# Down projection of tiles 4 to 31 moved into the recurrence, with 32-column high matmuls, 1 - z and the logits' copy on ScalarE

## The chip, the cores and the metric

The kernel runs on one core of a Trainium2 chip. The metric is the device time of one execution in microseconds, as the median of several executions. Inside the core, TensorE (PE) does the matmuls, VectorE (DVE) and ScalarE (ACT) do the elementwise work, GpSimd (POOL) and SyncE (SP) here mostly issue transfers. Each engine works through its own instructions in order; they meet only at semaphores.

## What is computed

4096 tokens (16 sequences of 256 steps) of 256 numbers go through two layers. The first is a gated feed-forward layer whose values are rounded to a 16-bit grid (`act_qdq`), so that the whole tensor's maximum has to be known before each rounding. The second is a gated recurrence over the 256 steps, whose states choose and feed 2 of 8 experts.

```python
# layer 0, after the conditioning has made x: rounding, then
o = act_qdq(gate * up)
return o @ lpbq_dequant(w_down).T          # the down projection
# x = x + that

# layer 1, the recurrence
z = jax.nn.sigmoid(xzt + h @ U_z + vz)
r = jax.nn.sigmoid(xrt + h @ U_r + vr)
hh = jnp.tanh(xht + r * h @ U + vh)
h_new = (1.0 - z) * h + z * hh
# then logits = h @ gate_w, top 2 of 8 experts, each with a capacity, gelu, projection
# x = x + that
```

## The kernel before

The tokens are ordered by step, so a tile of 128 tokens is 8 steps of the 16 sequences; there are 32 tiles (NT) and 8 blocks of 512 tokens (NB). Six stages run one after the other, with a barrier between them: `stage_logits`, `stage_gate_up`, `stage_down`, `stage_gru`, `stage_route`, `stage_experts`.

Numbers that need more than f16 are carried as two f16 parts, high and low, and a product is three matmuls (high by high, low weight by high, high weight by low).

`stage_down` works on all 8 blocks. For each, ScalarE scales R to integers (`qo`, L635), VectorE splits them into `qh` (L741) and `ql` (L743), TensorE does 36 matmuls of 512 columns (L715), VectorE adds the input x (`x1`, L752), ScalarE and VectorE split x1 into `x1h` and `x1l` (L648, L757), TensorE transposes x1 back (L704), and ScalarE copies the rows (L641), which SP sends to the output. Beside that GpSimd loads and splits the recurrence's weights (L668 to L692); these lie inside R, in a part that is free once three blocks are done. TensorE also multiplies the conditioning (24 small matmuls, L726).

`stage_gru` runs the 256 steps. The gates' sums lie in PSUM, a bank per gate and tile parity. `share_of_x` (L839) adds what x contributes to a tile, 48 matmuls of 128 columns: for tile 0 ahead of the loop, for tile c+1 between the recurrence's own matmuls of tile c. `recurrence` (L848 for the high part, L854 for the low) does 8 high matmuls of 16 columns, then what `between` says, then waits for the low part and does 4 low ones. A step calls it four times: gate R with the `gain` part of the state, Z with the whole state h, C with r times h, and R of the next step with the `kept` part. `beside(first, count)` places 7 matmuls of `share_of_x` in a step (steps 1 to 7 of a tile); in step 0 it places `finished_tile`, which transposes the previous tile's states (L862) and makes the expert logits (L867).

ScalarE does the sigmoid of R (L932), that of Z (L934) and the tanh (L943) of each step, and one copy of a finished tile's rows in steps 2 to 5 (L923). VectorE does 13 operations a step: rhh, rh, rhl, zc = 1 - z (L1004), kepth, kept, keptl, gainh, gain, gainl, hh, Hf, hl; after these stands one small operation of the routing in steps 3 to 7 (`after_tile`), the first of which is the copy of the logits out of PSUM (L969). The sequence is written by hand; no scheduler moves it.

SP waits in the recurrence for each tile's rows and stores them into `state_rows`; at the stage's start it loads the 2 MB table `iota`.

Of the kernel before, what the change touches and what calls it, by code (L numbers as in the profile page):

```python
# [16 lines left out]
F32 = mybir.dt.float32  # L17
F16 = mybir.dt.float16
# [527 lines left out]
SHARED = 3 * BLK  # L546


def gru_operands(keep):

    def view(o, start, shape, dt=F32):

        width = int(np.prod(shape)) // (2 if dt is F16 else 1)
        assert start + width <= SHARED
        flat = keep["R"][:, o, start:start + width]
        names = " ".join("abcd"[:len(shape)])
        return (flat.bitcast(F16) if dt is F16 else flat).rearrange(f"p ({names}) -> p {names}", **dict(zip("abcd", shape)))

    weight = (GATES, K, D)
    keep["raw"] = [view(n, 0, weight) for n in range(2)]  # L560
    keep["cond_w"] = view(2, 0, weight)
    keep["wh"], keep["wl"] = (view(o, 0, (2,) + weight, F16) for o in (3, 4))
    share = (GATES * K, BATCH)
    keep["vf"], keep["vh"], keep["vl"] = view(5, 0, share), view(5, 96, share, F16), view(5, 144, share, F16)
    keep["idsc"], keep["condT"], keep["bias"] = view(5, 192, (P,), F16), view(5, 256, (K, BATCH)), view(5, 288, (GATES * K,))
    keep["gwraw"], keep["gwh"], keep["gwl"] = view(5, 296, (K, E)), view(5, 312, (K, E), F16), view(5, 320, (K, E), F16)


def stage_down(nc, a, keep):
# [3 lines left out]
    raw, cond_w, wh, wl, condT, bias, gwraw, gwh, gwl, idsc, vf, vh, vl = (  # L573
        keep[n] for n in ("raw", "cond_w", "wh", "wl", "condT", "bias", "gwraw", "gwh", "gwl", "idsc", "vf", "vh", "vl"))
    x1h, x1l, wTh, wTl, scal, R, cst = (keep[n] for n in ("x0h", "x0l", "wTh", "wTl", "scal", "R", "cst"))
    D0 = 2 * K * F
    with ExitStack() as ctx:
        s = Space(nc, ctx, "dn")
        xin = [s.sb(f"xin{i}", [P, K, BLK], F32) for i in range(2)]
        qo = [s.sb(f"qo{i}", [P, FO, BLK], I16) for i in range(2)]  # L580
# [7 lines left out]
        d_g, d_c, g_hi, g_scaled, g_lo, bias_sc, v_mm, v_done = (
            s.sem(n) for n in ("d_g", "d_c", "g_hi", "g_scaled", "g_lo", "bias_sc", "v_mm", "v_done"))
        d_x = [s.sem(f"d_x{i}") for i in range(2)]  # L590
        d_out, d_dummy, stored = keep["d_out"], s.sem("d_dummy"), s.sem("stored")
# [15 lines left out]

        with nc.Block() as block:  # L608
            @block.sync
            def _(sp):  # L610
                xT = a["xT"].rearrange("(k p) n -> p k n", p=P)
                sp.sem_inc(stored, 1)
                for t in range(CT):
                    for k in range(K):
                        sp.dma_start(a["out"][N + t * P:N + (t + 1) * P, k * P:(k + 1) * P], cst[:, 0:P]).then_inc(d_dummy, 16)
                for par in range(2):
                    sp.dma_start(xin[par][:], xT[:, :, par * BLK:(par + 1) * BLK]).then_inc(d_x[par], 16)

                def one(j, par):
                    sp.wait_ge(rows_done, j + 2)  # L620
                    sp.dma_start(a["out"][bass.ds(j * BLK, BLK), :].rearrange("(c p) n -> p c n", p=P), rows[:]).then_inc(d_out, 16)
                    if before(j, 2):
                        sp.wait_ge(x1_done, j + 1)
                        sp.dma_start(xin[par][:], xT[:, :, bass.ds((j + 2) * BLK, BLK)]).then_inc(d_x[par], 16)
                    if before(j, 1):
                        sp.wait_ge(d_out, 16 * j + 16)
                        sp.sem_inc(stored, 1)
                blocks(sp, one)
                sp.wait_ge(d_dummy, 16 * K * CT)

            @block.scalar
            def _(act):
                def integers(j, par):
                    act.wait_ge(ql_done, j + 1)
                    act.activation(qo[par][:], R[:, :, bass.ds(j * BLK, BLK)], ACT.Copy, scale=column(scal, S_CO)).then_inc(qo_done, 1)  # L635
# [8 lines left out]
                def one(j, par):
                    if before(j, 2):
                        integers(j + 2, par)
                    act.wait_ge(x1_done, j + 1)
                    act.activation(x1h[:, :, bass.ds(j * BLK, BLK)], x1[par][:], ACT.Copy, scale=SC).then_inc(hi_done, 1)  # L648
                    if isinstance(j, int) and j == NB - 2:

                        act.wait_ge(v_mm, 1)
                        act.wait_ge(bias_sc, 1)
                        for n in range(GATES * K):
                            act.activation(vf[:, n], ps_v[:, n * BATCH:(n + 1) * BATCH], ACT.Identity, scale=SC,
                                           bias=bias[:, n:n + 1]).then_inc(v_done, 1)
                    if not isinstance(j, int) or j > 0:
                        rows_out(j - 1)

                act.sem_inc(rows_done, 1)
                integers(0, 0)  # L660
                integers(1, 1)
                blocks(act, one)
                rows_out(NB - 1)
# [805 lines left out]
```

## Time and profile before

| | us |
|---|---|
| median of 3 runs (lowest, highest) | 1446.31 (1446.01, 1447.47) |
| the profiled execution's own time | 1447.68 |
| its span in the profile | 1445.9 |
| stage_down, 287.45 to 378.57 | 91.1 |
| stage_gru, first gate R to last, 383.5 to 953.9 | 570.4 |
| from there to the experts' dense work at 1003.5 | 49.6 |
| the experts, 1003.5 to the end | 442.4 |

Every time below is one of the profiled execution, counted from the span's start. Times of single instructions overlap in the records: a matmul's record reaches from its start until its result is written, so the pace of a row of them is read from how much longer a record of more of them is. The granted clock of TensorE is given as a share of 2.4 GHz: 1.00 is 2.4 GHz, 0.50 is 1.2 GHz.

### The profile page before, as it was taken

The numbers are of one execution on the slowest core, as the hardware profiler recorded it, in microseconds if no ns is written. First come the engines' busy times: TensorE is split into PE (matmuls) and PEld (weight loads), VectorE is DVE, ScalarE is ACT, GpSimd is POOL, SyncE is SP. The second block draws the span as 40 slices with busy tenths as digits, with TensorE's granted clock in tenths as the row PEclk, the third lists the DMA queues.
The fourth block names the chain that finished last, engine by engine and source line by source line (L and its number), as shares of the span: only waits on it lengthen the run. The fifth ranks groups of instructions, "written<-read, shape, count | busy, mean of one in ns | idle before, by whom it ended". The sixth has DMA issues, their size and how long they took to land. (4 is left out here: it accounts for less than half of the span.)

```text
span 1445.9 us, 45112 instructions
## 1 busy us (share of the span) xinstructions
PE 1331.0 (92%) x18961; PEld 980.5 (68%) x18961; DVE 1086.0 (75%) x4430; ACT 549.3 (38%) x1408; POOL 254.9 (18%) x194
## 2 busy tenths in 40 slices
PE   6799998088799999999999999975999999999996
PEld 3344443044688888888888888862767767767766
DVE  7567999947488888888888888874666666666662
ACT  0357847344223223323223333321444444444442
POOL 0000000046000000000000000005255355355423
PEclk9899999589755555555555555556999999999998
DMA  6000000053300000000000000034145365255213
GB/s 211 1 1 0 1 0 1 4 157 117 121 11 11 11 11 11 11 11 11 11 11 11 11 11 11 11 100 134 22 114 110 42 114 110 41 114 111 41 19 37
DMA packets 50969, 68.29 MB, mean 47 GB/s; under 512 B 9072, under 2 KB 40976, under 8 KB 50512
## 3 DMA queue, kind: packets, MB, share of 16 engines
q0 software_dynamic: 16176, 23.70, 10.4%
q1 hardware_dynamic: 32752, 39.38, 8.5%
q8 instruction: 148, 2.42, 0.7%
q10 hardware_dynamic: 1840, 2.36, 0.5%
q14 instruction: 53, 0.43, 0.1%
HBM read 44.97 MB, written 20.45 MB: 45 GB/s over the span
## 5 line engine op out<-in xcount | busy, mean ns | idle before, releaser
L1262 PE MATMUL ex_ps_f<-all_shared,all_ewh_fc 128*128 128x512 f16 (+1 forms) x768 | 206.7, 346 | 0.5 <-DVE all_shared L1335 0.5
L1207 POOL DMA_INDIRECT ex_got<-state_rows,all_gidx x80 | 86.7, 1083 | 638.9 <-POOLq L1058 614.9
L839 PE MATMUL gru_ps_g<-all_x0h,ffn_R 128*128 128x128 f16 x768 | 194.3, 273 | 4.1 <-PEq L608 4.1
L346 PE MATMUL gu_ps_p<-all_x0h,all_shared 128*128 128x512 f16 x576 | 173.4, 383 | 6.9 <-DVE all_x0l L448 6.9
L1277 PE MATMUL ex_ps_y<-all_ewh_pj,ex_Gl 128*128 128x256 f16 x640 | 174.4, 273 | 0.0
L1277 PE MATMUL ex_ps_y<-all_ewh_pj,ex_Gh 128*128 128x256 f16 x640 | 174.4, 273 | 0.0
L1277 PE MATMUL ex_ps_y<-all_ewl_pj,ex_Gh 128*128 128x256 f16 x640 | 174.4, 273 | 0.0
L1218 POOL DMA_INDIRECT out_dram<-ex_y,all_sidx x80 | 124.6, 1557 | 222.3 <-ACT ex_y L1319 220.1
L1306 ACT ACTIVATE ex_gel<-ex_ps_f,all_fcb 128x512 f32<-128x512 f32 (+1 forms) x192 | 118.0, 615 | 115.5 <-PE ex_ps_f L1262 115.5
L932 ACT ACTIVATE gru_r<-gru_ps_g 128x32 f32<-128x32 f32 x256 | 50.5, 197 | 241.4 <-PE gru_ps_g L854 241.4
L1262 PE MATMUL ex_ps_f<-all_shared,all_ewl_fc 128*128 128x512 f16 (+1 forms) x384 | 133.0, 346 | 0.0
L1359 DVE SCALAR_TENSOR_TENSOR ex_Gl<-ex_gel,ex_Gh 128x512 f16<-128x512 f32 (+1 forms) x192 | 115.8, 603 | 6.6
L1262 PEld LDWEIGHTS ex_ps_f<-all_shared,all_ewh_fc 128*128 128x128 f16 x768 | 75.6, 98 | 58.7 <-issue 1.9
L346 PE MATMUL gu_ps_p<-all_x0l,all_shared 128*128 128x512 f16 x288 | 110.2, 383 | 0.0
L346 PEld LDWEIGHTS gu_ps_p<-all_x0h,all_shared 128*128 128x128 f16 x576 | 56.7, 99 | 76.1 <-DVE all_x0l L448 7.1
L839 PE MATMUL gru_ps_g<-all_x0l,ffn_R 128*128 128x128 f16 x384 | 105.5, 275 | 0.0
L715 PE MATMUL dn_ps_d<-dn_qh,all_shared 128*128 128x512 f16 x192 | 58.5, 387 | 48.3 <-DVE dn_ql L743 48.3
L1357 DVE TENSOR_SCALAR ex_Gh<-ex_gel 128x512 f16<-128x512 f32 (+1 forms) x192 | 74.6, 389 | 37.5 <-ACT ex_gel L1306 28.4
L1319 ACT ACTIVATE ex_y<-ex_y,ex_got 128x256 f32<-128x256 f32 x80 | 40.6, 508 | 154.9 <-DVE ex_y L1369 154.9
L848 PE MATMUL gru_ps_g<-gru_rhh,ffn_R 128*128 128x16 f16 x2048 | 98.0, 177 | 0.7
L1369 DVE SCALAR_TENSOR_TENSOR ex_y<-ex_ps_y,all_pjb 128x256 f32<-128x256 f32 x80 | 33.7, 422 | 86.4 <-PE ex_ps_y L1277 86.4
L848 PE MATMUL gru_ps_g<-gru_kepth,ffn_R 128*128 128x16 f16 x2040 | 97.2, 177 | 0.3
(197 smaller groups left out, 3208.7 us busy)
## 6 DMA issues: line engine op xcount, KB each, us to landing
all_wst_fc<-in_c_fc_dram SPq DMA_DIRECT2D x8, 1024.0 KB, 6.5
all_wst_pj<-in_c_proj_dram SPq DMA_DIRECT2D x8, 1024.0 KB, 10.6
state_rows<-gru_rows SPq DMA_DIRECT2D x33, 128.0 KB, 1.7
lg_xin<-in_xT_dram SPq DMA_DIRECT2D x8, 512.0 KB, 6.9
dn_xin<-in_xT_dram SPq DMA_DIRECT2D x8, 512.0 KB, 4.3
out_dram<-dn_rows SPq DMA_DIRECT2D x8, 512.0 KB, 3.1
all_shared<-in_iota_dram SPq DMA_DIRECT2D x1, 2048.0 KB, 7.9
out_dram<-all_cst SPq DMA_DIRECT2D x20, 64.0 KB, 1.7
```

What stands on the lines that cost most here:

```text
L346: ins = pe.matmul(ps[bank][:], w, x, start=(n == 0), stop=(n == 3 * K - 1))
L715: ins = pe.matmul(ps_d[par][m][:], w, x, start=(n == 0), stop=(n == 3 * FO - 1))
L839: pe.matmul(o, w, x, start=(m == 0 and j == 0), stop=True, skip_group_check=True)
L848: pe.matmul(outs[m], w[:, 0, g, k, m * P:(m + 1) * P], high(k), start=False, stop=True, skip_group_check=True)
L932: act.activation(r[:], gate(R_, par, st), ACT.Sigmoid, scale=INV2).then_inc(r_done, 1)
L1207: pool.indirect_dma_start(out=got[p][:, t], out_offset=None, in_=table, in_offset=bass.IndirectOffsetOnAxis(ap=gidx[:, n:n + 1], axis=0))\
L1218: pool.indirect_dma_start(out=out, out_offset=bass.IndirectOffsetOnAxis(ap=sidx[:, n:n + 1], axis=0), in_=y[n % RY][:], in_offset=None, co ...
L1262: ins = pe.matmul(ps_f[u % RFC][:, 0:nt * P], w, x, start=(n == 0), stop=(n == 3 * K - 1))
L1277: ins = pe.matmul(ps_y[t % 2][:, 0:D], x[gb][:, k, cs], w[p][1][:, k], start=(n == 0), stop=(n == 3 * HM - 1))
L1306: act.activation(gel[u % RG][:, 0:w], ps_f[u % RFC][:, 0:w], ACT.Gelu, scale=INV2, bias=fcb[:, e * HM + m:e * HM + m + 1]).then_inc(gel_do ...
L1357: dve.tensor_scalar(Gh[gb][:, m, 0:w], gel[u % RG][:, 0:w], SC, None, ALU.mult).then_inc(g_hi, 1)
L1359: dve.scalar_tensor_tensor(out=Gl[gb][:, m, 0:w], in0=gel[u % RG][:, 0:w], scalar=SC, in1=Gh[gb][:, m, 0:w], op0=ALU.mult, op1=ALU.subtrac ...
```

## The change

It does five things.

- `stage_down` now handles only block 0 (tiles 0 to 3), in two halves of the inner dimension, and the recurrence's operands get memory of their own. Their loads are issued by SP instead of GpSimd; their splits are done by ScalarE and VectorE instead of GpSimd. The conditioning's 24 matmuls stand ahead of the down projection.
- Tiles 4 to 31 are projected inside `stage_gru`. In tile c, ScalarE and VectorE make the integers and their parts for tile c+4, TensorE does the 36 matmuls of tile c+3 (128 columns each, 6 per step in steps 2 to 7), and x1, its parts, its transposes and its rows are made for tile c+2.
- The high matmuls of `recurrence` read their 16 columns twice (32 columns) and write the second copy into the unused half of the bank.
- zc is made by ScalarE as a sigmoid with the sign of its scale turned, ahead of z; `after_tile`'s operations stand ahead of gainh instead of after hl; the logits' copy is one of ScalarE.
- SP stores and loads tile by tile, sends the 20 small stores of a constant into the output's spare rows here, and loads `iota` near the end.

```diff
 def stage_down(nc, a, keep):
...
             @block.sync
             def _(sp):
...
+                for g in range(GATES):
+                    sp.dma_start(cond_w[:, g], a["C_gru"][g].rearrange("(k p) n -> p k n", p=P)).then_inc(d_c, 16)
+                sp.dma_start(xin[:], a["xT"].rearrange("(k p) n -> p k n", p=P)[:, :, 0:BLK]).then_inc(d_x, 16)
+                sp.wait_ge(qo_done, HALVES)
+                for n, name in enumerate(("U_gru", "W_gru")):
+                    for g in range(GATES):
+                        sp.dma_start(raw[n][:, g], a[name][g].rearrange("(k p) n -> p k n", p=P)).then_inc(d_g[n], 16)
...
 def stage_gru(nc, a, keep):
...
                 def recurrence(g, par, step, high, low, low_ready, between=lambda: None):
...
+                    twice = psg[g][par][:].rearrange("p (a c) -> p a c", a=2)
+                    wide = [P, 2, BATCH]
                     for m in range(K):
+                        both = twice[:, :, m * P + step * BATCH:m * P + (step + 1) * BATCH]
                         for k in range(K):
                             for w in (wh, wl):
-                                pe.matmul(outs[m], w[:, 0, g, k, m * P:(m + 1) * P], high(k), start=False, stop=True,
-                                          skip_group_check=True)
+                                pe.matmul(both, w[:, 0, g, k, m * P:(m + 1) * P], high(k).unsqueeze(1).to_broadcast(wide),
+                                          start=False, stop=True, skip_group_check=True)
...
+                def down(n, first, count):
+
+                    i, par = n - LEAD, n % 2
+                    for d in range(first, first + count):
+                        m, k, part = d // (3 * FO), d % (3 * FO) // 3, d % 3
+                        w0 = D0 + k * D + m * P
+                        w, x = pair_products(wTh[:, w0:w0 + P], wTl[:, w0:w0 + P], qh[par][:, k], ql[par][:, k])[part]
+                        if d == 0:
+                            pe.wait_ge(x1_done, K * i)
+                            pe.wait_ge(ql_done, THIRDS * (i + 1))
+                        ins = pe.matmul(ps_d[m], w, x, start=(d == 0), stop=True, skip_group_check=True)
+                        if d == 3 * FO * K - 1:
+                            ins.then_inc(down_mm, 1)
...
+                backs = [(4, 6), (5, 2)]
...
+                                if st >= 2 and first < 6 and LEAD <= c + 3 < NT:
+                                    down(c + 3, 6 * (st - 2) + first, count)
+                                if (st, first) in backs and LEAD <= c + 2 < NT:
+                                    x_back(c + 2, backs.index((st, first)))
...
                             act.wait_ge(z_mm, t + 1)
-                            act.activation(z[:], gate(Z_, par, st), ACT.Sigmoid, scale=INV2).then_inc(z_done, 1)
-                            if 2 <= st < 6:
-                                if st == 2:
+                            act.activation(zc[:], gate(Z_, par, st), ACT.Sigmoid, scale=-INV2).then_inc(zc_done, 1)
+                            act.activation(z[:], gate(Z_, par, st), ACT.Sigmoid, scale=INV2)
+                            if 6 <= st < 6 + K and LEAD <= c + 2 < NT:
+                                x_rows(c + 2, st - 6)
...
                             act.activation(th[:], gate(C_, par, st), ACT.Tanh, scale=INV2).then_inc(t_done, 1)
...
+                            if st == 1 and LEAD <= c + 2 < NT:
+                                x_high(c + 2)
+                            if st == 1 and c > 0:
+                                logits(c)
+                            if 2 <= st < 5 and c + 4 < NT:
+                                integers(c + 4, st - 2)
+                            if st >= 5 and c + 4 < NT:
+                                high(c + 4, st - 5)
...
-                            dve.wait_ge(z_done, t + 1)
-                            dve.tensor_scalar(zc[:], z[:], -1.0, 1.0, ALU.mult, ALU.add).then_inc(dv, 1)
-                            dve.wait_ge(dv, 5 * t + 2)
+                            dve.wait_ge(zc_done, t + 1)
...
+                            if st < K and LEAD <= c + 2 < NT:
+                                x1_part(c + 2, st)
+                            if st in after_tile and c > 0:
+                                after_tile[st](c)
...
+                            if 2 <= st < 2 + K and LEAD <= c + 2 < NT:
+                                x_low(c + 2, st - 2)
+                            if st >= 5 and c + 4 < NT:
+                                low(c + 4, st - 5)
```

How TensorE's instructions stand in a step of a middle tile, from the gain part's matmuls to those of r times h (gru_gainh is the high gain part, gru_ps_g a gate's bank). Before:

```order
L848 MATMUL gru_ps_g<-gru_gainh,ffn_R 128x16 [waits gru_gain_hi]
L848 MATMUL gru_ps_g<-gru_gainh,ffn_R 128x16 x7
L839 MATMUL gru_ps_g<-all_x0l,ffn_R 128x128
L854 MATMUL gru_ps_g<-gru_gainl,ffn_R 128x16 [waits gru_gain_lo]
L854 MATMUL gru_ps_g<-gru_gainl,ffn_R 128x16 x3
L848 MATMUL gru_ps_g<-gru_hh,ffn_R 128x16 [waits gru_h_hi]
```

and the same place in step 5 of a tile after the change (gru_ps_d is the down projection's bank; the high matmuls alternate between the two weight parts, and repeats are left out):

```order
L806 MATMUL gru_ps_g<-gru_gainh,gw_wl 128x2x16
L794 MATMUL gru_ps_g<-all_x0h,gw_wl 128x128
L826 MATMUL gru_ps_d<-gru_qh,all_shared 128x128
L812 MATMUL gru_ps_g<-gru_gainl,gw_wh 128x16 [waits gru_gain_lo]
L812 MATMUL gru_ps_g<-gru_gainl,gw_wh 128x16 x3
L806 MATMUL gru_ps_g<-gru_hh,gw_wh 128x2x16 [waits gru_h_hi]
...
L794 MATMUL gru_ps_g<-gw_vl,gw_idsc 128x128
L826 MATMUL gru_ps_d<-gru_ql,all_shared 128x128
L826 MATMUL gru_ps_d<-gru_qh,all_shared 128x128
L835 MATMUL gru_ps_t<-all_cst,gru_x 128x128
L806 MATMUL gru_ps_g<-gru_rhh,gw_wh 128x2x16 [waits gru_rh_hi]
```

Each place that held one matmul of x's share now holds one of the down projection behind it, the place ahead of r times h holds four, and once per tile there is a transpose of x1 there too.

VectorE, from kepth to the end of a step and into the next. Before:

```order
L1001 TENSOR_TENSOR gru_rhl<-gru_rh,gru_rhh 128x32 [waits gru_dv]
L1004 TENSOR_SCALAR gru_zc<-gru_z 128x32 [waits gru_z_done]
L1006 TENSOR_TENSOR gru_kepth<-gru_zc,gru_Hf 128x32 [waits gru_dv]
L1007 TENSOR_TENSOR gru_kept<-gru_zc,gru_Hf 128x32
L1009 TENSOR_TENSOR gru_keptl<-gru_kept,gru_kepth 128x32 [waits gru_dv]
L1013 SCALAR_TENSOR_TENSOR gru_gainh<-gru_z,gru_th 128x32 [waits gru_t_done]
```

After, at the turn from step 7 to step 0, where an extra operation stands both after hl and ahead of gainh:

```order
L1073 TENSOR_TENSOR gru_hl<-gru_Hf,gru_hh 128x2x16 [waits gru_dv]
L1036 TENSOR_TENSOR gru_ql<-gru_qo,gru_qh 128x256 [waits gru_qh_done]
L1047 TENSOR_TENSOR gru_rhh<-gru_r,gru_Hf 128x32 [waits gru_r_done]
L1048 TENSOR_TENSOR gru_rh<-gru_r,gru_Hf 128x32
L1050 TENSOR_TENSOR gru_rhl<-gru_rh,gru_rhh 128x32 [waits gru_dv]
L1053 TENSOR_TENSOR gru_kepth<-gru_zc,gru_Hf 128x32 [waits gru_zc_done]
L1054 TENSOR_TENSOR gru_kept<-gru_zc,gru_Hf 128x32
L1056 TENSOR_TENSOR gru_keptl<-gru_kept,gru_kepth 128x32 [waits gru_dv]
L1024 SCALAR_TENSOR_TENSOR gru_x<-gru_ps_d,all_scal,gru_xin 128x128 [waits gru_down_mm,gru_xt_mm,gru_d_xin0]
L1065 SCALAR_TENSOR_TENSOR gru_gainh<-gru_z,gru_th 128x32 [waits gru_t_done]
```

zc is gone from this engine; the wait for z became a wait for ScalarE's zc; one wider operation stands in at most two places of a step.

## Rows read from the trace of the kernel before

**Rows 1.** Busy time by stage: stretch, length, each engine (instructions), PEclk, DMA share, GB/s

```profile
287.45:378.57 91.12, 74.30 (x376) 38.24 (x377) 50.51 (x40) 39.51 (x38) 41.07 (x25) 0.93 0.40 129
389.10:936.00 546.90, 546.90 (x13513) 480.77 (x13514) 476.78 (x3358) 165.20 (x856) 0.00 (x0) 0.50 0.04 11
```

**Rows 2.** One step at 2.4 GHz, in time: start, us, engine, line, out<-in

```profile
386.80 0.20 ACT L943 ACTIVATE gru_th<-gru_ps_g 128x32 f32<-128x32 f32 x1 [0.47 <-PE gru_ps_g L854]
387.03 0.19 DVE L1013 SCALAR_TENSOR_TENSOR gru_gainh<-gru_z,gru_th 128x32 f16<-128x32 f32 x1
387.36 0.19 DVE L1016 TENSOR_TENSOR gru_gainl<-gru_gain,gru_gainh 128x32 f16<-128x32 f32 x1
387.61 0.26 PE L854 MATMUL gru_ps_g<-gru_gainl,ffn_R 128*128 128x16 f16 x4
387.79 0.19 DVE L1021 TENSOR_TENSOR gru_hl<-gru_Hf,gru_hh 128x32 f16<-128x32 f32 x1
387.90 0.20 ACT L932 ACTIVATE gru_r<-gru_ps_g 128x32 f32<-128x32 f32 x1 [0.91 <-PE gru_ps_g L854]
388.13 0.19 DVE L998 TENSOR_TENSOR gru_rhh<-gru_r,gru_Hf 128x32 f16<-128x32 f32 x1 [0.15 <-ACT gru_r L932]
388.33 0.20 ACT L934 ACTIVATE gru_z<-gru_ps_g 128x32 f32<-128x32 f32 x1 [0.23 <-PE gru_ps_g L854]
388.38 0.36 PE L848 MATMUL gru_ps_g<-gru_rhh,ffn_R 128*128 128x16 f16 x8
388.46 0.19 DVE L1001 TENSOR_TENSOR gru_rhl<-gru_rh,gru_rhh 128x32 f16<-128x32 f32 x1
388.57 0.17 DVE L1004 TENSOR_SCALAR gru_zc<-gru_z 128x32 f32<-128x32 f32 x1
389.01 0.20 ACT L943 ACTIVATE gru_th<-gru_ps_g 128x32 f32<-128x32 f32 x1 [0.31 <-PE gru_ps_g L854]
389.11 0.19 DVE L1009 TENSOR_TENSOR gru_keptl<-gru_kept,gru_kepth 128x32 f16<-128x32 f32 x1
```

**Rows 3.** All gate R activations: count, ns min/median/max, first and last start

```profile
L932 ACT ACTIVATE gru_r<-gru_ps_g x256: 197/197/198, 383.5 to 953.9; 128x32 f32<-128x32 f32 x128
```

**Rows 4.** The granted clock at the recurrence's start; columns as in rows 1

```profile
378.57:382.00 3.43, 3.40 (x33) 3.43 (x34) 0.43 (x6) 0.00 (x0) 0.00 (x0) 0.50 1.08 342
384.00:386.00 2.00, 2.00 (x59) 1.76 (x60) 1.68 (x13) 0.39 (x2) 0.00 (x0) 1.00 0.71 295
388.00:390.00 2.00, 2.00 (x53) 1.64 (x50) 1.70 (x13) 0.66 (x4) 0.00 (x0) 0.78 0.00 0
```

**Rows 5.** stage_down in time: start, us, queue or engine, line, out<-in, count

```profile
287.45 10.79 SPq L615 DMA_DIRECT2D out_dram<-all_cst  x20
294.00 0.63 PE L715 MATMUL dn_ps_d<-dn_ql,all_shared 128*128 128x512 f16 x1
294.43 1.06 PE L715 MATMUL dn_ps_d<-dn_qh,all_shared 128*128 128x512 f16 x2
350.03 2.75 PE L726 MATMUL dn_ps_v<-ffn_R 128*128 128x16 f32 x24
358.45 0.59 PE L715 MATMUL dn_ps_d<-dn_qh,all_shared 128*128 128x512 f16 x2
358.88 0.38 PE L715 MATMUL dn_ps_d<-dn_ql,all_shared 128*128 128x512 f16 x1
360.39 1.04 PE L704 MATMUL dn_ps_t<-all_cst,dn_x 128*128 128x128 f32 x8
371.30 1.06 ACT L648 ACTIVATE all_x0h<-dn_x 128x1024 f16<-128x1024 f32 x1 [6.25 <-DVE dn_x L752]
```

**Rows 6.** DVE operations of stage_down by line: count, duration ns min/median/max

```profile
L743 DVE TENSOR_TENSOR dn_ql<-dn_qo,dn_qh x8: 1757/1759/1759, 291.4 to 355.6; 128x3072 f16<-128x3072 int16 x8
L752 DVE SCALAR_TENSOR_TENSOR dn_x<-dn_ps_d,all_scal,dn_xin x16: 740/743/751, 303.0 to 370.5; 128x512 f32<-128x512 f32 x16
```

**Rows 7.** DMA issues: out<-in, queue, count, KB each, median us to landing

```profile
ffn_R<-in_C_gru_dram POOLq DMA_DIRECT2D x3, 256.0 KB, 3.3
```

More of the change, by code:

```diff
@@ L545 @@
 GATES = 3
[L546 to L557, printed above, removed]
-    weight = (GATES, K, D)
[L560 to L566, printed above, removed]
+LEAD = BLK // P
@@ L586, in stage_down @@
         ps_t = [s.ps(f"t{i}", [P, 2, D]) for i in range(2)]
         ps_v = s.ps("v", [P, BLK])
[L588 to L591, printed above, removed]
+        d_g = [s.sem(f"d_g{n}") for n in range(2)]
+        d_x, d_c, d_out = s.sem("d_x"), s.sem("d_c"), keep["d_out"]
@@ L604, in before, with half @@
-        def before(j, n):
-            return not isinstance(j, int) or j + n < NB
+        def half(h):
+            return slice(h * OS, (h + 1) * OS)
         with nc.Block() as block:
@@ L610, in _ @@
             def _(sp):
[L611 to L627, printed above, removed]
@@ L644, in one @@
[L644 to L657, printed above, removed]
@@ L659, in _ @@
[L659 to L663, printed above, removed]
+                for h in range(HALVES):
+                    act.activation(qo[:, half(h)], R[:, half(h), 0:BLK], ACT.Copy, scale=column(scal, S_CO)).then_inc(qo_done, 1)
+                act.wait_ge(v_mm, 1)
+                act.wait_ge(bias_sc, 1)
+                for n in range(GATES * K):
+                    act.activation(vf[:, n], ps_v[:, n * BATCH:(n + 1) * BATCH], ACT.Identity, scale=SC,
+                                   bias=bias[:, n:n + 1]).then_inc(v_done, 1)
@@ new lines, in _ @@
+                for n in range(2):
+                    act.wait_ge(d_g[n], 16 * GATES)
+                    act.activation(wh[:, n], raw[n], ACT.Copy, scale=SC).then_inc(g_hi, 1)
+                act.wait_ge(x1_done, K)
+                act.activation(x1h[:, :, 0:BLK], x1[:], ACT.Copy, scale=SC).then_inc(hi_done, 1)
+                act.wait_ge(tr, 1)
+                for h in range(2):
+                    r = act.activation(rows[:, 2 * h:2 * h + 2], ps_t[h][:], ACT.Copy)
+                r.then_inc(rows_done, 1)
@@ L730, in _ @@
-                pe.sem_inc(mm, 1)
-                pe.sem_inc(tr, 1)
-                blocks(pe, one)
-                rows_back(NB - 1, (NB - 1) % 2)
+                        if h == HALVES - 1:
+                            ins.then_inc(mm, 1)
+                pe.wait_ge(x1_done, K)
+                for c in range(LEAD):
+                    for k in range(K):
+                        ins = pe.transpose(ps_t[c // 2][:, c % 2, k * P:(k + 1) * P], x1[:, k, c * P:(c + 1) * P],
+                                           cst[:, C_ID:C_ID + P])
@@ L761, in _ @@
-                dve.sem_inc(ql_done, 2)
-                split(0, 0)
-                blocks(dve, one)
-                dve.wait_ge(lo_done, NB)
+                for h in range(HALVES):
+                    dve.wait_ge(qo_done, h + 1)
+                    dve.tensor_copy(qh[:, half(h)], qo[:, half(h)]).then_inc(qh_done, 1)
+                    dve.wait_ge(qh_done, h + 1)
+                    dve.tensor_tensor(ql[:, half(h)], qo[:, half(h)], qh[:, half(h)], ALU.subtract).then_inc(ql_done, 1)
+                dve.wait_ge(v_done, GATES * K)
@@ L818, in _ @@
+                for p in range(2):
+                    sp.wait_ge(d_xout[p], 16 * (REST // 2))
+                sp.wait_ge(keep["d_out"], 16)
+                sp.wait_ge(d_dummy, 16 * K * CT)
                 sp.wait_ge(row_done, NT + 2)
[L820 removed]
+                sp.dma_start(table[NT * P:(NT + 1) * P, 0:2 * D], rows[0][:].bitcast(U16)).then_inc(d_tab[0], 16)
             @block.tensor
@@ L1132, in _ @@
                        .then_inc(ones_ready, 1)
-                dve.wait_ge(keep["d_tab"], 16 * (NT + 1))
+                for p in range(2):
+                    dve.wait_ge(keep["d_tab"][p], 16 * (NT // 2 + 1 - p))
                 dve.wait_ge(inverted, 1)
```

326 lines of the change are left out of this document (183 added, 143 removed).

## The prediction

> **What bounds the kernel now.** I read the busy time by stage first. TensorE is busy for all of the 546.9 us of the recurrence, but at 0.50 of its clock, and `stage_down` takes 91.1 us ahead of it [rows 1]. "Busy" overlaps in the records, so the second view is one step in time. At 2.4 GHz the tanh starts at 386.80 and again at 389.01: a step is 2.21 us [rows 2]. Over all 256 steps, mostly at 1.2 GHz, the gate R activations lie (953.9 - 383.5) / 255 = 2.237 us apart [rows 3]. Half the clock costs 1%, so the matmuls don't set the step. A chain does, which I count from gainh's start at 387.03: gainl +0.33, its matmuls +0.58, the sigmoid of R +0.87, rhh +1.10, its high matmuls +1.35, rhl +1.43, the tanh +1.98, and 0.23 later the next gainh (r to rhh takes 0.23 too), +2.21 [rows 2]. What stands in TensorE's gaps is free as long as it ends before those points.
>
> The third view is the granted clock at the recurrence's start. It is 0.50 while `share_of_x` of tile 0 runs without a gap, 1.00 at 384 to 386, 0.78 over 388 to 390, and 0.50 for the rest [rows 1, 4]. So TensorE rose after a gapless stretch and fell again in the recurrence, which did not keep it up.
>
> **Term 1, stage_down shrinks.** It is 91.1 us now [rows 1]. Afterwards its path is, from its start:
> - six loads issued by SP at 10.79 / 20 = 0.54 us each (3.2 us), the last landing 3.3 us later [rows 5, 7]: 6.5 us. The first half's integers and splits are ready sooner (L743 takes 1.76 us for a whole block, half that here [rows 6]).
> - 24 conditioning matmuls, 2.75 us at 2.4 GHz [rows 5]; TensorE has been idle for 40 us and is low, so I take twice that less the last record's tail, 5.2 us; 2.7 is the lower end. Now 11.7.
> - 36 matmuls of 512 columns. Their pace is 1.06 - 0.63 = 0.43 us at 1.2 GHz and 0.59 - 0.38 = 0.215 at 2.4 [rows 5]. I take 12 low and 24 high: 5.2 + 5.2 = 10.4 (all high 7.7, all low 15.5). Now 22.1.
> - the second x1 operation 0.74 [rows 6], x1h 1.06 [rows 5], two row copies like it 1.06, then the barrier, about 1.2 by the end of the stage now. Now 26.2.
> The splits of the weights (two ScalarE operations of 1,536 elements, six VectorE ones of 512 at about 0.7 us) are hidden under the 36 matmuls, if their 1.5 MB land by about +15 us. The saving is 91.1 - 26.2 = 65 us, with bounds of 60 and 70.
>
> **Term 2, the recurrence at 2.4 GHz.** The paces there are (0.36 - 0.26) / 4 = 25 ns for a small matmul [rows 2] and 0.215 / 4 = 54 ns for 128 columns [rows 5]. In steps 2 to 7 of 28 tiles each place holds twice as many wide matmuls:
> - gain: 0.25 + 8 x 0.025 + 2 x 0.054 = 0.56, the low part may start at 0.58.
> - h: 0.68 + 0.20 + 0.11 = 0.99, hl (+0.76) plus 0.25 is 1.01.
> - ahead of r times h: 1.11 + 4 x 0.054 = 1.33 against 1.35.
> - r times h: 1.35 + 0.20 + 0.11 = 1.66 against rhl's 1.68.
> All fit, by 20 ns, so the 1,008 new matmuls cost nothing; an error of 10 ns in 168 steps gives 2 us. The transpose of x1 in step 5 (8 in 1.04 us, 0.11 each [rows 5]) does not fit: 28 x 0.11 = 3 us. The one in step 4 stands behind the kept part, where TensorE is some 0.2 us ahead.
>
> **The 32-column matmuls.** No row has this shape. From one side, 128 columns take 54 ns, so 32 need a quarter, less than the 25 ns pace of the 16-column ones: nothing. From the other, a second read could cost a second pace, 8 x 25 ns twice on the chain, 0.4 us a step, 102 us in all. I take nothing, since the pace is that of 128 columns at 512 too and follows the columns. The Trainium skill (TensorE: Matmul & The Clock Gate, section "Wait — 56ns, not 53.3ns?") has a floor of about 25 ns between matmuls however few the columns; the 25 ns above agrees.
>
> **VectorE and ScalarE.** Dropping zc moves kepth 0.21 earlier (zc starts 388.57, and keptl 389.11 was only 0.13 ahead of gainh at 389.24). So 0.23 us is free ahead of gainh, and as much between hl (387.79, the engine is free at 387.90) and rhh at 388.13 [rows 2]. The new operations: x1 of 128 elements from PSUM, between 0.19 us for 32 and 0.74 for 512 [rows 2, 6], about 0.11 more than a small one, so 0.22 of the engine; the low split of 256 elements, (1.76 - 0.19) / 3,040 per element [rows 2, 6], again 0.22. They fit narrowly. Removing zc gives no gain by itself, as gainh waits for the tanh. ScalarE's zc starts when z does now (388.33) and ends before 388.57. Its integers of 256 elements (about 0.4 us) follow the tanh, 0.9 us ahead of the next r. SP has one wait per tile and no one near behind it; the 20 small stores and `iota` have many us of cover. The logits' copy ahead of the last rows costs 0.2 us at the end.
>
> **The sum.** From first to last gate R: 255 x 2.204 = 562.0, plus 3.1 and 1.7 = 566.8 against 570.4: -3.6. With -64.7 for the stage and +0.2 for the end it is -68.1: a span of 1377.8. The profiled execution took 1447.68 us for a span of 1445.9, 1.4 above the median, so I take the difference from the median: 1446.3 - 68.1 = **1378 us**.
>
> **Why the clock should be high.** At 1.2 GHz the pace is 107 ns for 128 columns (0.43 / 4 [rows 5]) and, I take it, 27 for the others. Steps 2 to 7 then hold 48 x 0.027 + 13 x 0.107 = 2.7 us of matmuls, more than the chain: TensorE runs gapless for 16 us per tile, as in the stretch that raised it [rows 4]. Whether it stays up at 2.4 GHz, where the same work is 1.9 us of 2.2, no row shows: the steps that lost the clock had 7 wide matmuls, dense stages 36 of 512 in a row. I take "stays", with the doubled columns in its favour.
>
> **Rivals.**
> 1. *It falls once per tile.* Steps 0 and 1 hold no down projection, and step 0 has only transposes and tiny matmuls. It falls there and the next steps run low until the gapless work raises it. Price: a step at 1.2 GHz takes 2.7 against 2.2, 0.48 more; one such step per tile is 28 x 0.48 = 13 us, two are 27, half of one 7. Time: 1391 (1385 to 1405). For it: the fall at 389 [rows 4]. Against: step 1 has doubled columns.
> The Trainium skill (TensorE: Matmul & The Clock Gate, Part 4) says that transposes don't count as work for the clock as matmuls do; by that rule step 0 would be near idle for it, and this rival would be the forecast. No run here shows it apart.
> 2. *VectorE is late.* If each of 7 extra operations per tile takes 0.1 us more than its gap, the chain is 28 x 0.7 = 20 us longer: 1398. It decides from 0.23 us of VectorE per operation.
> 3. *The clock stays at 1.2 GHz (slower).* Then TensorE is the bound in steps 2 to 7: 28 x 6 x 0.48 = 81 us, transposes 28 x 0.22 = 6. Without the 2.4 GHz gain of -8: 1446.3 + 87 - 65 + 0.2 = 1469. It decides where the low state lasts over about 80% of those steps. For it: 547 us at 0.50 [rows 1]. Against: those had gaps.
> 4. *The double read costs a pace* (the change doesn't do what it says): 1378 + 102 = 1480.
>
> **How the numbers follow.** Forecast 1378 (1370 to 1385): 0.56. Rival 1: 0.25. Rival 2: 0.10. Rival 3: 0.06. Rival 4: 0.03. The range 1369 to 1401 takes in the forecast, rival 1 and most of rival 2, about 0.9, and the 5 us either way of term 1. A measurement of this kernel tells about 0.2%, 3 us, from no change. Slower is rivals 3 and 4, 0.09; the same 0.01, for a rival 3 that holds only in part; faster 0.90.
>
> **What the profile would show.** Term 1: the first matmul of `share_of_x` at 314 +- 5. Term 2: gate R activations 2.20 us apart in steps 2 to 7, and 0.1 more in step 5; PEclk 0.9 or more over the recurrence. Rival 1: 0.50 in the steps after each tile's turn, those 2.7 us long. Rival 2: 2.3 us steps at a high clock, with VectorE's extra operation running into rhh or gainh. Rival 3: 2.7 us steps and 0.50 throughout. Rival 4: high matmuls 50 ns apart. I am wrong if the stage ends after 320, or if most steps are above 2.25 us.

## The result and the profile after

| | before | after |
|---|---|---|
| median of the runs | 1446.80 us (1446.01 to 1447.47, 4 runs) | 1381.45 us (1378.71 to 1383.62, 4 runs) |
| profiled execution: time, span | 1447.68 us, 1445.9 us | 1382.39 us, 1380.0 us |
| mean granted clock of the span | 0.764 | 0.940 |

The ratio is 0.9544 (95% interval 0.9526 to 0.9561): 65.4 us less, where 68 less were forecast. The predicted 1378 us is 3.4 us too low; the range of 1369 to 1401 holds the result.

The page shows the granted clock at full speed for nearly the whole recurrence (slices 10 to 25), where it was 0.50 before [rows 1]; in slice 26, the last 25 us of the recurrence, it falls. TensorE's busy share and the clock, in 40 slices of 34.5 us:

```profile
PE   6799999149999999999999999749999999999996
PEclk9899999669999999999999999659999999999998
```

Busy time by stretch, in the columns of [rows 1] (the engines stand in the order PE, PEld, which is TensorE's weight loads, DVE, ACT, POOL; then the clock): `stage_down`, first to last gate R activation, and a stretch inside it to which I come back:

```profile
287.45:313.00 25.55, 15.81 (x68) 9.81 (x68) 9.84 (x15) 8.77 (x13) 1.50 (x5) 0.69 0.36 115
318.39:887.13 568.74, 552.22 (x15119) 503.25 (x15115) 492.41 (x3410) 277.48 (x1431) 0.00 (x0) 0.96 0.09 29
409.28:412.70 3.42, 3.42 (x85) 3.20 (x82) 2.81 (x19) 1.99 (x11) 0.00 (x0) 0.51 0.15 43
```

All gate R activations, which answer to [rows 3]:

```profile
L953 ACT ACTIVATE gru_r<-gru_ps_g x256: 197/198/198, 318.4 to 887.2; 128x32 f32<-128x32 f32 x128
```

The first one comes 65.1 us sooner than before (383.5), and from the first to the last it is 568.7 us instead of 570.4. From the last one to the end of the span it is 492.8 instead of 492.0. So of the 65.9 us that the span lost, 65.1 lie ahead of the recurrence, 1.7 in it, and 0.8 are given back behind it. No run takes the shortened stage apart: what it saved is read from these times alone.

The shortened stage in time (it starts at 287.2), which answers to [rows 4, 5]:

```profile
295.02 5.30 PE L648 MATMUL dn_ps_v<-gw_condT,gw_cond_w 128*128 128x16 f32 x24 [46.66 <-DMA gw_cond_w<-in_C_gru_dram]
300.16 1.01 PE L658 MATMUL dn_ps_d<-dn_qh,all_shared 128*128 128x512 f16 x2
303.52 0.38 PE L658 MATMUL dn_ps_d<-dn_ql,all_shared 128*128 128x512 f16 x1
303.74 0.59 PE L658 MATMUL dn_ps_d<-dn_qh,all_shared 128*128 128x512 f16 x2
309.77 0.75 DVE L689 SCALAR_TENSOR_TENSOR dn_x<-dn_ps_d,all_scal,dn_xin 128x512 f32<-128x512 f32 x1 [1.11 <-PE dn_ps_d L658]
310.56 1.06 ACT L623 ACTIVATE all_x0h<-dn_x 128x1024 f16<-128x1024 f32 x1 [6.36 <-DVE dn_x L689]
311.71 1.08 ACT L626 ACTIVATE gw_rows<-dn_ps_t 128x512 f32<-128x512 f32 x2
313.65 0.22 PE L794 MATMUL gru_ps_g<-all_x0h,gw_wh 128*128 128x128 f16 x1 [1.98 <-PEq L594]
```

The steps of the prediction stand here one below the other: the conditioning waits for the DMA of C_gru until 295.02 and takes 5.30 us at the low clock; the down projection changes from 1.01 us for two matmuls to 0.59 when the clock rises at 303.5; then x1, its high part, the row copies and the barrier. The first matmul of `share_of_x` is at 313.65, 26.4 us after the stage's start.

A step of the recurrence with the down projection in it, from gate R of step 5 of tile 11, which answers to [rows 2]:

```profile
525.45 0.18 PE L806 MATMUL gru_ps_g<-gru_hh,gw_wh 128*128 128x32 f16 x1
525.48 0.18 PE L806 MATMUL gru_ps_g<-gru_hh,gw_wl 128*128 128x32 f16 x1
...
525.63 0.20 ACT L953 ACTIVATE gru_r<-gru_ps_g 128x32 f32<-128x32 f32 x1 [0.51 <-PE gru_ps_g L812]
...
525.86 0.19 DVE L1047 TENSOR_TENSOR gru_rhh<-gru_r,gru_Hf 128x32 f16<-128x32 f32 x1
...
526.04 0.22 PE L826 MATMUL gru_ps_d<-gru_qh,all_shared 128*128 128x128 f16 x1
526.06 0.20 ACT L955 ACTIVATE gru_zc<-gru_ps_g 128x32 f32<-128x32 f32 x1 [0.23 <-PE gru_ps_g L812]
526.10 0.28 PE L835 MATMUL gru_ps_t<-all_cst,gru_x 128*128 128x128 f32 x1
526.15 0.19 ACT L956 ACTIVATE gru_z<-gru_ps_g 128x32 f32<-128x32 f32 x1
...
526.21 0.18 PE L806 MATMUL gru_ps_g<-gru_rhh,gw_wh 128*128 128x32 f16 x1
```

The 32-column matmuls start 25 ns apart, the pace of the 16-column ones before. rhh begins 0.23 us after r, and its matmuls 0.35 us after that, where [rows 2] show 0.25 (388.13 to 388.38): the transpose of x1 (L835) stands in front of them. Over all tiles the median distance from one gate R to the next is 2.23 and 2.22 us in steps 0 and 1, 2.20 in steps 2, 3, 4, 6 and 7, and 2.28 in step 5.

The clock did fall, nine times. Eight times it is at 0.50 for 3.4 us, at the turn of every fourth tile or so: the third stretch above is the one at 409.3. The ninth fall, at 873.5, lasts beyond the recurrence's end. Gate R activations around the one at 409.3:

```profile
407.11 0.20 ACT L953 ACTIVATE gru_r<-gru_ps_g 128x32 f32<-128x32 f32 x1 [0.60 <-PE gru_ps_g L812]
409.35 0.20 ACT L953 ACTIVATE gru_r<-gru_ps_g 128x32 f32<-128x32 f32 x1 [0.94 <-PE gru_ps_g L812]
411.70 0.20 ACT L953 ACTIVATE gru_r<-gru_ps_g 128x32 f32<-128x32 f32 x1 [0.38 <-PE gru_ps_g L812]
414.19 0.20 ACT L953 ACTIVATE gru_r<-gru_ps_g 128x32 f32<-128x32 f32 x1 [0.51 <-PE gru_ps_g L812]
```

The steps take 2.35 (step 1) and 2.49 us (step 2) instead of 2.22 and 2.20, 0.4 us for the fall. Over the whole recurrence the mean of step 1 is 0.025 us above its median and that of step 2 0.072, so the falls cost 32 x 0.097 = 3.1 us, an estimate from these means.

### The profile page after: what moved, and what is told of

Its sections match the earlier page's. It is cut to its first block and busy times, and to the rows that moved or that the text cites. A ratio compares the mean times of both kernels' runs of the same rounds, so it can differ in the third digit from the quotient of the medians.

```text
span 1380.0 us, 46862 instructions
## 1 busy us (share of the span) xinstructions
PE 1255.9 (91%) x19717; PEld 955.6 (69%) x19717; DVE 1040.5 (75%) x4313; ACT 624.2 (45%) x1923; POOL 215.9 (16%) x174
## 5 line engine op out<-in xcount | busy, mean ns | idle before, releaser
L826 PE MATMUL gru_ps_d<-gru_qh,all_shared 128*128 128x128 f16 x672 | 148.4, 221 | 0.0
L806 PE MATMUL gru_ps_g<-gru_gainh,gw_wh 128*128 128x32 f16 x1024 | 87.2, 180 | 15.9 <-DVE gru_gainh L1065 5.6
L806 PE MATMUL gru_ps_g<-gru_rhh,gw_wh 128*128 128x32 f16 x1024 | 87.7, 180 | 0.7
L806 PEld LDWEIGHTS gru_ps_g<-gru_gainh,gw_wh 128*128 128x128 f16 x1024 | 62.4, 96 | 36.7 <-DVE gru_gainh L1065 8.0
L794 PE MATMUL gru_ps_g<-all_x0h,gw_wh 128*128 128x128 f16 x384 | 85.0, 222 | 2.0 <-PEq L594 2.0
```

Of the source, the lines that this page charges most:

```text
L794: pe.matmul(o, w, x, start=(m == 0 and j == 0), stop=True, skip_group_check=True)
L806: pe.matmul(both, w[:, 0, g, k, m * P:(m + 1) * P], high(k).unsqueeze(1).to_broadcast(wide), start=False, stop=True, skip_group_check=True)
L826: ins = pe.matmul(ps_d[m], w, x, start=(d == 0), stop=True, skip_group_check=True)
```

## The experiments

The theory after the result: the doubled columns keep TensorE's clock up, so that a step stays at the chain's 2.20 us; what the recurrence lost against the forecast is in step 5 (the transpose), in steps 0 and 1, and in the falls of the clock at a tile's turn. The rivals to it: the columns are beside the point, and the down projection's matmuls alone hold the clock; the down projection costs time by itself; the falls cost nothing. Each ratio is to the kernel before on the same chip, where it took 1448.46 us beside the runs with changed columns, with 3 down matmuls and with 1 - z on VectorE, 1449.12 beside the changed kernel's repeat and the first three fillers, and 1449.05 beside the last two runs. "Low" is the time at 0.50 from the first gate R of the recurrence to its last but one (38.7 us in 9 stretches in the changed kernel's first profile).

**The changed kernel with 16-column high matmuls**

```diff
-    pe.matmul(both, w[...], high(k).unsqueeze(1).to_broadcast(wide), ...)
+    pe.matmul(outs[m], w[...], high(k), ...)
```

> The changed kernel with high matmuls of 16 columns again, everything else kept. Theory A (the doubled columns are what keeps TensorE's clock up): the clock falls at the turn of every tile, with its two steps without down projection, and may stay at 0.50 through the steps with it. A step at 0.50 with 13 wide matmuls takes 2.7 us instead of 2.2, so the time lies between 1381 + 28 x 0.48 = 1395 us (one such step per tile) and 1381 + 28 x 6 x 0.48 = 1462 us (all of them), and the granted clock over the recurrence between 0.5 and 0.8. Rival B (the 36 down matmuls per tile alone keep the clock up): 1381 us within 4 us, clock over the recurrence above 0.9.

Measured: 1422.97 us, ratio 0.9822 (0.979 to 0.9854). Busy time by stretch, first over many tiles, then of one step at the low clock:

```profile
330.00:600.00 270.00, 265.67 (x6723) 251.22 (x6721) 222.79 (x1509) 125.74 (x642) 0.00 (x0) 0.74 0.08 23
533.07:535.78 2.71, 2.71 (x67) 2.71 (x64) 1.85 (x14) 1.25 (x6) 0.00 (x0) 0.50 0.19 54
```

TensorE is no less busy than with 32 columns, but its clock is 0.74: about 340 us low in 29 stretches. In a low step TensorE has no gap for 2.71 us, just the prediction's 2.7. Steps 2 and 3 have that as their median, while steps 6 and 7, by then back at the high clock, have 2.20. The recurrence takes 609.7 us instead of 568.7: the doubled columns are worth 41 us there, with nothing computed from them. Without them TensorE, and no longer the chain, sets the time of steps 2 to 4 in most tiles.

**The kernel before with 32-column high matmuls**

```diff
+    twice = psg[g][par][:].rearrange("p (a c) -> p a c", a=2)
...
-    pe.matmul(outs[m], w[...], high(k), ...)
+    pe.matmul(both, w[...], high(k).unsqueeze(1).to_broadcast(wide), ...)
```

> The kernel before with 32-column high matmuls alone. Theory A: the clock of the recurrence goes from 0.50 to 0.8 or more, and as its steps are set by the chain, they go from 2.237 to about 2.21 us: 255 x 0.03 = 7 us less, 1439 to 1441 us, with high matmuls still 25 to 27 ns apart. Rival B (the columns don't hold the clock): clock 0.50, time 1446.8 within 1 us. Rival C (the second read costs a pace): steps of 2.6 us, 1550 us.

Measured: 1441.92 us, ratio 0.9948 (0.9927 to 0.9969). The same stretch as in [rows 1], and the gate R activations:

```profile
389.10:936.00 546.90, 546.90 (x13694) 450.95 (x13695) 479.68 (x3401) 167.38 (x868) 0.00 (x0) 0.93 0.04 12
```

```profile
L935 ACT ACTIVATE gru_r<-gru_ps_g x256: 197/197/198, 387.9 to 951.0; 128x32 f32<-128x32 f32 x128
```

The clock goes from 0.50 to 0.93 in this stretch by this edit alone, and the recurrence from 570.4 to 563.1 us. So the columns lift the clock without the down projection, and the second read costs no pace. The down projection lifts it too, but by much less: with 16 columns it takes the low time from 563 us (before) to 339 (the run above), with 32 from 84.5 (this run, 22 stretches) to 38.7. Whether it is the columns read or the second copy written that counts, no run separates. (In the profiled execution, at 1445.11 us the second slowest of seven, the first gate R came 4.4 us later than before, in a stage that the edit doesn't touch; the medians are 6.5 us apart, about what the recurrence lost.)

**The changed kernel with 3 of the 36 down matmuls of each tile**

```diff
     for d in range(first, first + count):
+        if d not in (0, 3 * FO * K // 2, 3 * FO * K - 1):
+            continue
```

> The changed kernel with 3 instead of 36 down matmuls per tile in the recurrence (it leaves the other 33 out, so x1 of tiles 4 to 31 is not computed); all waits, VectorE and ScalarE work stay. Theory A (at 2.4 GHz the down matmuls fit into TensorE's gaps): the steps without a fall of the clock stay at 2.20 us, and the time is 1381 us within 4. Rival D (they do cost, 20 ns or more in each of 168 steps): 1377 us or less. If the clock falls more often without them, the steps at 0.50 are 2.24 us and not 2.7, so even that costs at most 8 us.

Measured: 1377.9 us, ratio 0.9512 (0.9482 to 0.9542), beside 0.9541 (0.9524 to 0.9558) for the changed kernel run again as it is (1383.04 us). The totals don't decide between theory A and rival D; the steps do. The recurrence is 565.4 us. Step 5 has a median of 2.20 us instead of 2.28; steps 2, 3, 4, 6 and 7 are unchanged. So the 924 matmuls left out cost nothing in those steps at the high clock, but with them in the same place as the transpose, TensorE is 0.08 us late there: 28 x 0.08 = 2.2 us. Low are 61.6 us in 16 stretches, more than with them (38.5 in 9), at less cost: the mean of step 2 is 2.22 us instead of 2.28, as TensorE has less to do there when the clock is low. The down projection helps to hold the clock and is what makes a fall dear.

**The changed kernel run again**

> The changed kernel itself, as the reference for the other runs of this group: 1381 us within 4, with the clock at 0.50 for one short stretch in every fourth tile or so.

It is the reference for the group: recurrence 568.6 us, nine stretches, and per-step medians within 0.004 us of the first profile.

**1 - z back on VectorE**

```diff
-    act.activation(zc[:], gate(Z_, par, st), ACT.Sigmoid, scale=-INV2).then_inc(zc_done, 1)
-    act.activation(z[:], gate(Z_, par, st), ACT.Sigmoid, scale=INV2)
+    act.activation(z[:], gate(Z_, par, st), ACT.Sigmoid, scale=INV2).then_inc(zc_done, 1)
...
+    dve.tensor_scalar(zc[:], z[:], -1.0, 1.0, ALU.mult, ALU.add).then_inc(dv, 1)
```

> The changed kernel with 1 - z back on VectorE, ScalarE's second sigmoid gone, everything else kept. Theory (moving it freed the gap ahead of gainh that x1's parts and the routing's operations use): steps 0 and 1 get 0.2 us longer in 28 tiles, steps 4 to 7 0.06 to 0.1 in 31: 11 + 8 to 12 us, 1400 us within 5. Rival (there was room anyway): 1381 us within 3.

Measured: 1408.01 us, ratio 0.972 (0.969 to 0.9749), dearer than forecast. The recurrence is 26 us longer than the changed kernel's. ScalarE and VectorE around gainh in step 0, in the changed kernel:

```profile
515.55 0.19 DVE L1056 TENSOR_TENSOR gru_keptl<-gru_kept,gru_kepth 128x32 f16<-128x32 f32 x1
515.66 0.20 ACT L968 ACTIVATE gru_th<-gru_ps_g 128x32 f32<-128x32 f32 x1 [0.39 <-PE gru_ps_g L812]
515.67 0.35 DVE L1024 SCALAR_TENSOR_TENSOR gru_x<-gru_ps_d,all_scal,gru_xin 128x128 f32<-128x128 f32 x1
515.93 0.18 DVE L1065 SCALAR_TENSOR_TENSOR gru_gainh<-gru_z,gru_th 128x32 f16<-128x32 f32 x1
```

and with 1 - z on VectorE:

```profile
522.49 0.20 ACT L967 ACTIVATE gru_th<-gru_ps_g 128x32 f32<-128x32 f32 x1 [0.47 <-PE gru_ps_g L812]
522.60 0.19 DVE L1057 TENSOR_TENSOR gru_keptl<-gru_kept,gru_kepth 128x32 f16<-128x32 f32 x1
522.72 0.35 DVE L1023 SCALAR_TENSOR_TENSOR gru_x<-gru_ps_d,all_scal,gru_xin 128x128 f32<-128x128 f32 x1
522.99 0.18 DVE L1066 SCALAR_TENSOR_TENSOR gru_gainh<-gru_z,gru_th 128x32 f16<-128x32 f32 x1
```

gainh starts 0.27 us after the tanh in the first, against 0.23 in [rows 2], so x1's operation fits but for 0.04 us: that is why steps 0 and 1 are 0.02 to 0.03 longer. (In tiles 0 and 30 of the changed kernel, which have no such operation, step 0 takes 2.20.) In the second it starts 0.50 after it; the queue is a quarter of a microsecond late, 56 x 0.25 = 14 us. The rest is in the other steps (2.31 in steps 2 and 5, 2.25 to 2.26 in 4, 6 and 7) and in a clock that falls at every tile's turn (116 us low in 31 stretches), though TensorE's work is the same.

**Idle matmuls at the tile's turn** (the filler: 8 in step 0 and 6 in step 1, whose sums are never read)

```diff
 def beside(first, count):
+    for _ in range({0: {0: 2, 1: 2, 2: 2, 4: 1, 5: 1}, 1: {0: 1, 1: 1, 2: 2, 4: 1, 5: 1}}.get(st, {}).get(first, 0)):
+        pe.matmul(psg[Z_][1 - par][:, D:D + P], wh[:, 0, 0, 0, 0:P], x1h[:, 0, 0:P], ...)
```

> The changed kernel with 8 idle 128-column matmuls in step 0 and 6 in step 1 of each tile (their sum goes to the unused half of a gate's bank and is never read), in the places where the other steps have their down matmuls. Theory A (the clock falls at the turn because TensorE has too little to do there, and each fall costs 0.1 to 0.4 us in the next two or three steps): no stretch at 0.50 inside the recurrence ahead of the last tile, recurrence 4 us shorter, 0.3% faster than the changed kernel: 1377 us. Rival (the fall has another cause, or the filler is on the chain): falls stay, or steps 0 and 1 get longer, 1381 us or more.

Measured: 1383.0 us, ratio 0.9546 (0.9527 to 0.9565), no change in time, where 1377 was expected. Busy time by stretch:

```profile
330.00:600.00 270.00, 263.30 (x7475) 246.86 (x7474) 236.39 (x1631) 135.49 (x692) 0.00 (x0) 1.00 0.09 25
600.00:880.00 280.00, 272.02 (x7645) 253.25 (x7642) 242.82 (x1678) 133.95 (x700) 0.00 (x0) 0.98 0.10 31
```

The falls are gone but for two at the end (low 14.8 us), and the means of steps 1 and 2 fall to 2.217 and 2.203, some 3 us in all. They were given back in two places. The step ahead of each turn, from gate R of step 7 to gate R of step 0, went from 2.20 to 2.26:

```profile
514.55 0.19 DVE L1070 TENSOR_TENSOR gru_gainl<-gru_gain,gru_gainh 128x32 f16<-128x32 f32 x1
...
514.77 0.27 PE L863 MATMUL gru_ps_g<-all_x0h,gw_wh 128*128 128x128 f16 x2
514.88 0.25 PE L812 MATMUL gru_ps_g<-gru_gainl,gw_wh 128*128 128x16 f16 x4
...
515.16 0.20 ACT L955 ACTIVATE gru_r<-gru_ps_g 128x32 f32<-128x32 f32 x1 [0.66 <-PE gru_ps_g L812]
```

The pair of idle matmuls (L863) stands ahead of gainl's: these start 0.33 us after gainl's start, where [rows 2] have 0.25 (387.36 to 387.61). That is 31 x 0.06 = 1.9 us. The second place is one stall of about 1 us in step 3 of tile 30:

```profile
861.27 0.18 PE L806 MATMUL gru_ps_g<-gru_hh,gw_wl 128*128 128x32 f16 x1 [0.88 <-issue]
861.27 0.10 PEld L794 LDWEIGHTS gru_ps_g<-gw_vl,gw_idsc 128*128 128x128 f16 x1 [0.96 <-issue]
```

TensorE stands between two queued matmuls and waits for nothing that the profile shows. It is in the same step in this kernel and in the next two (1.7 and 1.4 us there), not in the changed kernel or in the last two; the kernel with 3 down matmuls per tile has one of 0.56 us in step 2 of tile 30, so the filler is not needed for it. In these three filler kernels the clock's first fall (860.7, 861.0 and 859.8) lies within 1 us of the stall's end. What it is, and which of the two leads to the other, stays open.

**The same filler as 14 f16 transposes**

```diff
-        pe.matmul(psg[Z_][1 - par][:, D:D + P], wh[:, 0, 0, 0, 0:P], x1h[:, 0, 0:P], ...)
+        pe.transpose(psg[Z_][1 - par][:, D:D + P // 2].bitcast(F16), x1h[:, 0, 0:P], idh)
```

> As the filler run, but with 14 f16 transposes of 128 columns in place of the 14 matmuls, at the same places. If transposes keep the clock up as matmuls of the same size do: as the filler run, no falls, 1377 us. If they don't count as work: the clock falls in every fourth tile as in the changed kernel, 1381 us.

Measured: 1383.64 us, ratio 0.9544 (0.9527 to 0.956). The stretches as above:

```profile
330.00:600.00 270.00, 263.27 (x7466) 246.70 (x7464) 236.41 (x1631) 135.77 (x691) 0.00 (x0) 1.00 0.08 25
600.00:880.00 280.00, 270.88 (x7604) 251.42 (x7602) 241.79 (x1669) 133.13 (x695) 0.00 (x0) 0.99 0.10 31
```

Low are 9.8 us in 2 stretches, against 14.8 with the matmuls. Here transposes held the clock up as matmuls did, so this run answers what the prediction's rival 1 left open. The time, as with the matmuls, missed the 1377 us. The Trainium skill (TensorE: Matmul & The Clock Gate, Part 4) says that a transpose does not count as busy for the clock in the same way; for f16 transposes of 128x128 among other matmuls this trace differs, and the measurement decides.

**The filler, and the second transpose of x1 behind slot 5**

```diff
-    backs = [(4, 6), (5, 2)]
+    backs = [(4, 6), (5, 6)]
```

> The filler run with the second transpose of x1 moved in step 5 from ahead of r times h's matmuls to behind the kept part's high ones. Theory (it was the one thing that did not fit into a gap, 0.08 us in each of 28 tiles): step 5 falls from 2.28 to 2.20, 2.3 us less than the filler run, 1375 us. Rival (the kept part has no room either): step 5 or step 6 stays above 2.25, 1377 us.

Measured: 1380.55 us, ratio 0.9522 (0.9506 to 0.9538), 2.5 us less than the filler run, where 2.3 less were expected; the 1375 us were missed, as the filler itself had gained nothing. Step 5 is 2.209 instead of 2.282.

**The transpose moved, without a filler** (the same edit to `backs`, on the changed kernel)

> The changed kernel with one edit: the second transpose of x1 stands ahead of slot 6 of step 5, behind slot 5, instead of ahead of slot 2, where it put step 5 at 2.28 us against 2.20 of its neighbours. Theory A, the 0.08 us are the place of this transpose, ahead of the matmuls that r times H feeds: step 5 at 2.20 to 2.21, 0.07 x 28 = 2.0 us less, 1380 to 1381 us; the clock's falls stay at 9 stretches, some 38 us. Rival B, the transpose costs its 0.08 us wherever it stands: step 5 or step 6 at 2.28 and 1383 us. With the filler the same move gave 2.5 us, but beside other changes of the clock.

Measured: 1380.31 us, ratio 0.9524 (0.9508 to 0.9539). Step 5 is 2.209, the falls are as many as before (40.4 us low in 9 stretches): the 0.08 us were the place of the transpose. In the profiled executions the recurrence is only 0.8 us shorter (568.0 instead of 568.7), though step 5 gives back 2.0: most other steps are about 0.005 us longer, here as in the filler runs with the transposes and with the moved transpose and in the last run, and why is open.

**The transpose moved, and a filler without slot 0**

```diff
-    ... {0: {0: 2, 1: 2, 2: 2, 4: 1, 5: 1}, 1: {0: 1, 1: 1, 2: 2, 4: 1, 5: 1}} ...
+    ... {0: {1: 2, 2: 2, 4: 1, 5: 1}, 1: {1: 1, 2: 2, 4: 1, 5: 1}} ...
```

> The changed kernel with the transpose moved as in the run beside it, and the idle matmuls of 128 columns at a tile's turn, but without those of slot 0 (6 in step 0 and 5 in step 1 instead of 8 and 6). Theory A: the pair in slot 0 of step 0 stands ahead of what the first r of a tile waits for, so step 7 was 2.264 us instead of 2.20, 30 x 0.06 = 1.9 us; without it step 7 is 2.20, the clock still doesn't fall but for one or two stretches, and the time is 1377 to 1379 us. Rival B: 11 matmuls are too few, the clock falls as in the changed kernel, 4 us come back, and the time is that of the transposed move alone, 1380 to 1381 us. Rival C: the step before a tile's turn is longer whatever stands in slot 0, and nothing is won over 1380.5 us.

Measured: 1378.45 us, ratio 0.9514 (0.9498 to 0.953). Gate R:

```profile
L955 ACT ACTIVATE gru_r<-gru_ps_g x256: 197/198/199, 316.1 to 881.4; 128x32 f32<-128x32 f32 x128
```

11 idle matmuls hold the clock as 14 did (11.7 us low in 2 stretches). Step 7 is 2.209 again, and the recurrence takes 565.4 us, 2.6 less than with the transpose moved alone and 3.3 less than the changed kernel. By the medians it is the fastest version with all its work in it: 0.9514 beside 0.9541, 3.9 us. The intervals of the two, 0.9498 to 0.953 and 0.9524 to 0.9558, just overlap; the gains per step, not the totals, are what shows the two causes.

## Why the prediction came out as it did

- **Term 1** held. Saved are 65.1 us where 65 were said (91.1 - 26.2 is 64.9; the sum uses 64.7); the first matmul of `share_of_x` is at 313.65 (said: 314), the conditioning takes 5.30 us (5.2). Within it two errors cancel: the conditioning starts later than the 6.5 us after the stage's start that I worked out (it is 7.8; the six issues alone took 4.1 us instead of 3.2), and the clock rose after 8 down matmuls, not 12 (28 at the high pace instead of 24).
- **Term 2** was mis-sized: -3.6 us were said, -1.7 measured. The step that failed is "I take 'stays', with the doubled columns in its favour": the clock stays up for most of the time, but falls at every fourth tile's turn, and this costs 3.1 us. Three smaller terms go with it: the transpose costs 0.08 us, not 0.11 (2.2 instead of 3.1); steps 0 and 1 are 0.03 and 0.02 longer (1.5 us together), the price of x1's operation on VectorE, which I had put at nothing; and the 1.7 us of the sum, for which the prediction gives no working, aren't there. Nor does it work out its 2.204 us a step (its rows give 2.21), which came close to the measured 2.203. Sum: 255 x 2.203 = 561.8, + 2.2 + 1.5 + 3.1 = 568.6, against 568.7 measured.
- **32-column matmuls** at no cost held: 25 ns apart, and the kernel before is faster with them. Rival 4 is out.
- **VectorE** fits "narrowly", as said. The low splits take 0.28 us in their gaps and delay nothing that the steps' times show; x1's operation takes 0.35 where I worked out 0.30, and 0.26 us of the engine (515.67 to 515.93) where I took 0.22: that is the 0.04. Rival 2 is out. Its bound was close, though: with 1 - z back on the engine it came true at 26 us.
- **Rival 1** came in part: the place (a tile's turn, where no down projection stands) was right, the frequency (each tile) and so the price (7 to 27 us) were not. With 1 - z on VectorE, or with 16 columns, it does fall at nearly every tile. The transposes of step 0 do not by themselves explain the falls: as a filler, f16 transposes kept the clock up.
- **Rival 3** is out with 32 columns: 38.7 us low, not 540. Its price of a low step, 2.7 us, was measured in the kernel with 16 columns at 2.71.
- **The end**: +0.2 was said, +0.8 measured. In the other kernels of this study that have the same end, the time behind the last gate R lies between 491.1 and 493.3 us, so this difference is within what it varies by.
- The 3.4 us between forecast and result are then 1.9 of term 2, 0.6 of the end and less 0.4 of term 1, with the rounding 2.2 us of span; 0.6 lie around the span (2.4 us outside it, 1.8 before), and the rest is scatter of the medians.

## What to carry over

Where a chain of short steps leaves TensorE small matmuls with few columns, look at the granted clock, not at the busy share; columns that are computed for nothing at the same pace can hold the clock up, and they matter more (41 us of the recurrence here, against 7 in the kernel before) once the gaps are filled with work that only fits at the high clock. Work that is moved into gaps has to be placed by the point it must end before: one transpose and one pair of idle matmuls ahead of a chained matmul cost 2 us each; a few slots later the transpose cost nothing that step 5 or its neighbours show, and the other idle matmuls cost nothing where they stood. And offloading one small operation from the engine that receives the moved work was worth 26 us after the move; that it would have been worth nothing before, the prediction argues and no run shows.

## What the runs showed of the hardware that I had not expected

- The same instructions in the same order got a clock of 0.50 with 16 columns and 0.93 with 32, with TensorE busy for all 546.9 us in both.
- The clock fell in every fourth tile rather than in each or in none, at 71.7 us from one fall to the next in six of them (337.7, 409.3, 481.0, 552.7, 624.4, 696.1), and in a second execution of the same kernel at nearly the same tiles. Eleven idle matmuls per turn took all of them away but two at the end. Why it is every fourth one is open.
- Steps that are longer because of VectorE (1 - z there) also lose the clock: the same matmuls, spread over 2.3 to 2.5 us, were low for 116 us instead of 39.
- f16 transposes kept the clock up as well as matmuls of the same count (9.8 and 14.8 us low, against 38.5 without either).
